# A decoder layer on one core: the last FFN chunk and the first router logits placed ahead of a rarely taken branch

## The edit

PE's f_turn, f_turn3(0..2), f_up, f_logits(0..2) and f_down, and ACT's parts of them, stand ahead of the branch; the matmul that spreads the flag (bad_mm) comes after f_turn and f_turn3(0), and PE's branch after f_down. The general path redoes all of it (REDO). h_x and one xn3T move from vbuf, which the general path still reads, into the places of w2e for experts 6 and 7, whose loads wait for f_y and r_lg. PE's f_rank(0) comes behind both halves of f_down and the branch; DVE's place(0) moves behind chunk_norm of chunk 3. The side items of chunk 2 end at step 203 at the latest, instead of 206. Where the flag's wait stood for DVE, POOL's iotas wait for settled.

```diff
--- before.py
+++ after.py
@@ -73,6 +73,23 @@
 
 def ffn_items(q):
     return [("ft", q, k) for k in range(KD)] + [("fu", q, f) for f in range(NF1)] + [("fd", q, t) for t in range(TPC)]
+
+
+def redo_jobs():
+
+    first = [item for q in range(AHEAD) for item in ffn_items(q)]
+    routing = [item for q in range(AHEAD) for item in (("t3", q, 0), ("t3", q, 1), ("lg", q, 0))]
+    return first + routing + ffn_items(AHEAD)
+
+
+REDO = redo_jobs()
+
+
+def redo_reads(n):
+
+    return sum(kind in ("ft", "fu", "t3") or (kind == "fd" and q < AHEAD) for kind, q, _ in REDO[:n])
+
+
 VALUES_AT = ((0, 2), (2, 7), (7, MT))
 
 
@@ -94,7 +111,7 @@
             steps[k].append(item)
     for u in range(NQ * NG - 1):
         steps[MT * (u + 1) + 3].append(("ct", u, 0))
-    for q, (first, last) in enumerate(((141, 161), (164, 187), (188, 207))):
+    for q, (first, last) in enumerate(((141, 161), (164, 187), (188, 204))):
         free = [k for k in range(first, last) if not steps[k]]
         items = ffn_items(q)
         for n, item in enumerate(items):
@@ -252,8 +269,8 @@
         hT = [pbuf[:, 2 + b, :].rearrange("p (f n) -> p f n", f=NF) for b in range(2)]
 
         vx = vbuf[:, 0:MT * NH * VW].rearrange("p (t n) -> p t n", t=MT)
-        h_x = vbuf[:, 0:NF1 * QC].rearrange("p (f n) -> p f n", f=NF1)
-        xn3T = [x.rearrange("p (k n) -> p k n", k=KD) for x in (vbuf[:, 2048:3072], duo[:, 4096:5120])]
+        h_x = arena[:, 12288:14336].rearrange("p (f n) -> p f n", f=NF1)
+        xn3T = [x.rearrange("p (k n) -> p k n", k=KD) for x in (arena[:, 14336:15360], duo[:, 4096:5120])]
         lg, lmean, scan = (duo[:, c:c + n].rearrange("p (t e) -> p t e", e=E) for c, n in ((0, NT * E), (128, NT * E), (256, 2 * 20 * E)))
         lmax, top = duo[:, 576:576 + NT], duo[:, 592:592 + NT]
         xgT = [vbuf[:, 2560 + 256 * b:2816 + 256 * b].rearrange("p (k n) -> p k n", k=KD) for b in range(2)]
@@ -323,7 +340,7 @@
         m_ld = sem("m_ld"); m_mm = sem("m_mm"); m_max = sem("m_max"); m_exp = sem("m_exp"); m_tr = sem("m_tr")
         m_pT = sem("m_pT"); m_pv = sem("m_pv"); m_out = sem("m_out"); m_red = sem("m_red")
         b2_added = sem("b2_added"); res_kept = sem("res_kept")
-        m_res = sem("m_res"); redo_made = sem("redo_made"); redo_read = sem("redo_read"); redo_done = sem("redo_done"); redo_own = sem("redo_own")
+        m_res = sem("m_res"); redo_made = sem("redo_made"); redo_read = sem("redo_read"); redo_done = sem("redo_done"); redo_own = sem("redo_own"); settled = sem("settled")
         ks_ok = sem("ks_ok"); m_q = sem("m_q")
 
         f_tr = sem("f_tr"); f_xT = sem("f_xT"); f_h = sem("f_h"); f_relu = sem("f_relu"); f_y = sem("f_y"); f_res = sem("f_res")
@@ -441,6 +458,7 @@
                 sp.wait_ge(m_out, NT * NH + 1)
                 sp.dma_start(res[:, 0:AHEAD * TPC, :], res_keep.rearrange("(t p) n -> p t n", p=P)[:, 0:AHEAD * TPC, :]).then_inc(m_res, 16)
                 sp.wait_ge(redo_done, AHEAD)
+                sp.wait_ge(redo_made, len(REDO))
 
             sp.wait_ge(c_mm, 2 * STEPS)
             sp.wait_ge(c_xo, NQ * NG)
@@ -457,10 +475,12 @@
                 sp.dma_start(w2e[:, e, :].rearrange("p (f n) -> p f n", f=NF),
                              a["w2"][e].rearrange("(f p) n -> p f n", f=NF)).then_inc(ld_w2e, 16)
 
-            for e in range(E - 1):
+            for e in range(E - 2):
                 w2(e)
             sp.wait_ge(f_y, 2)
-            w2(E - 1)
+            sp.wait_ge(r_lg, TPC * AHEAD)
+            for e in (E - 2, E - 1):
+                w2(e)
             for q in range(NQ):
                 sp.wait_ge(row_st[q], 32)
             sp.dma_start(b2e, a["b2"].partition_broadcast(P)).then_inc(ld_b2e, 16)
@@ -526,7 +546,7 @@
             pool.tensor_tensor(res[:, :, :], res[:, :, :], b2_b.unsqueeze(1).to_broadcast([P, NT, D]), ALU.add).then_inc(b2_added, 1)
 
 
-            pool.wait_ge(f_h, 1)
+            pool.wait_ge(settled, 1)
 
             for dst, pattern, first, per_row in ((revi[:, :], [[-1, E]], E, 0), (bl_i, [[1, 24]], 0, 0), (tile_i, [[1, NT]], 0, 0),
                                                  (lane, [[1, P]], 0, 0), (pad_row, [[1, 1]], T, 1), (own_row, [[1, 1]], 0, 1)):
@@ -676,7 +696,7 @@
                     mm = pe.matmul(bank(b), v_s[:, kt, :], pbuf[:, i % 4, h * QC:h * QC + QC], start=(kt == first), stop=(kt == last))
                 return mm
 
-            def ffn(item, b):
+            def ffn(item, b, col=0):
                 kind, q, part = item
                 if kind == "ft":
                     for t in range(TPC):
@@ -686,7 +706,7 @@
                         mm = pe.matmul(bank(b), w1_x[:, c, part * P:part * P + P], xT[0][:, c, :], start=(c == 0), stop=(c == KD - 1))
                 else:
                     for f in range(NF1):
-                        mm = pe.matmul(bank(b, D), h_f[:, f, part * P:part * P + P], w2_x[:, f, :], start=(f == 0), stop=(f == NF1 - 1))
+                        mm = pe.matmul(psum[:, b, col:col + D], h_f[:, f, part * P:part * P + P], w2_x[:, f, :], start=(f == 0), stop=(f == NF1 - 1))
                 return mm
 
             def side(item):
@@ -821,8 +841,88 @@
             side(("ct", NQ * NG - 1, 0))
 
 
+            def f_turn():
+                pe.wait_ge(c_exp, 2 * STEPS)
+                pe.wait_ge(c_xo, NQ * NG)
+                for c in range(KD):
+                    for t in range(TPC):
+                        mm = pe.transpose(bank(c)[:, t * P:t * P + P], xo[:, AHEAD * TPC + t, c * P:c * P + P], ident[:, :])
+                    mm.then_inc(f_tr, 1)
+
+            def f_up():
+                pe.wait_ge(f_xT, 2)
+                for f in range(NF1):
+                    if f >= 3:
+                        pe.wait_ge(f_relu, f - 2)
+                    for c in range(KD):
+                        mm = pe.matmul(bank(2 + f % 3), w1_x[:, c, f * P:f * P + P], xT[1][:, c, :], start=(c == 0), stop=(c == KD - 1))
+                    mm.then_inc(f_h, 1)
+
+            def f_down(h):
+                if h == 0:
+                    pe.wait_ge(f_relu, NF1)
+                    pe.wait_ge(r_xT, 2 * AHEAD)
+                for t in (2 * h, 2 * h + 1):
+                    for f in range(NF1):
+                        mm = pe.matmul(psum[:, 6 + h, (t % 2) * D:(t % 2) * D + D], h_x[:, f, t * P:t * P + P], w2_x[:, f, :],
+                                       start=(f == 0), stop=(f == NF1 - 1))
+                mm.then_inc(f_y, 1)
+
+            def turn3_half(q, h, b):
+                for t in (2 * h, 2 * h + 1):
+                    for c in range(KD):
+                        mm = pe.transpose(psum[:, b + h, (2 * c + t % 2) * P:(2 * c + t % 2) * P + P],
+                                          res[:, q * TPC + t, c * P:c * P + P], ident[:, :])
+                return mm
+
+            def logits_of(q, t):
+                for c in range(KD):
+                    mm = pe.matmul(psum[:, 5, (q * TPC + t) * E:(q * TPC + t + 1) * E], xn3T[q % 2][:, c, t * P:t * P + P], wr[:, c, :],
+                                   start=(c == 0), stop=(c == KD - 1))
+                return mm
+
+            def f_turn3(q):
+                if q < AHEAD:
+                    pe.wait_ge(xn3_ok, q + 1)
+                if q >= 2:
+                    pe.wait_ge(r_xT, 2 * (q - 1))
+                for h in range(2):
+                    if q == AHEAD:
+                        pe.wait_ge(f_res, h + 1)
+                    turn3_half(q, h, turn3_banks[q % 2]).then_inc(r_tr, 1)
+
+            def f_logits(q):
+                if q == AHEAD:
+                    pe.wait_ge(r_used, 1)
+                for t in range(TPC):
+                    if t % 2 == 0:
+                        pe.wait_ge(r_xT, 2 * q + t // 2 + 1)
+                    logits_of(q, t).then_inc(r_lg, 1)
+
+            def f_rank(g):
+                t0, t1 = GROUPS[g]
+                n = (t1 - t0) * E
+                pe.wait_ge(r_one, g + 1)
+                if g:
+                    pe.wait_ge(r_used, g)
+                o_g = oneh[:, t0:t1, :].rearrange("p t e -> p (t e)")
+                pe.matmul(psum[:, 5, P:P + n], tri[:, :], o_g, start=True, stop=True)
+                pe.matmul(psum[:, 5, P + n:P + 2 * n], ones[:, :], o_g, start=True, stop=True).then_inc(r_rank, 1)
+
+            f_turn()
+            f_turn3(0)
             pe.wait_ge(bad_ok, 1)
-            pe.matmul(psum[:, 7, 0:1], ones[:, :], small[:, 0:1], start=True, stop=True).then_inc(bad_mm, 1)
+            pe.matmul(psum[:, 5, 0:1], ones[:, :], small[:, 0:1], start=True, stop=True).then_inc(bad_mm, 1)
+            f_up()
+            f_turn3(1)
+            pe.wait_ge(flag_ok, 1)
+            f_logits(0)
+            f_turn3(2)
+            f_logits(1)
+            f_logits(2)
+            f_down(0)
+            f_down(1)
+
             pe.wait_ge(flag_ok, 1)
             with pe.If(pe.value_load(again[0:1, 0:1], min_val=0, max_val=P) > 0):
                 with pe.Fori(0, NH) as h:
```

(196 more changed lines are left out.)

## The program it belongs to

```python
x = x + attn(layernorm(x))                     # cosine/sine scores, softmax, values, out
# cross attention over 1601 context rows, 16 heads of 16, then its FFN:
out = softmax(q @ k.T * scale) @ v
x = x + relu(out @ W1 + b1) @ W2 + b2          # 256 -> 512 -> 256
# experts:
xn = layernorm(x)
logits = xn @ Wr + br
idx, gates = argmax(logits), max(softmax(logits))
x = x + sum_e mask_e * gates * (gelu(xn @ W1[e] + b1[e]) @ W2[e] + b2[e])
```

## Baseline

| | before |
|---|---|
| median of 3 runs | 880.41 us (876.75 to 881.28) |
| the profiled execution | 876.23 us |
| its span | 874.4 us |
| mean granted TensorE clock | 0.969 |
| busy: PE, ACT, DVE, POOL | 802.5 (92%), 563.1 (64%), 308.0 (35%), 117.6 (13%) us |

### Profiler output for the unedited kernel

One profiled execution on the slowest core, in us unless ns is written; L12 is line 12 of the kernel. 1 busy time (PEld: TensorE's weight loads), 2 busy tenths in 40 slices (PEclk: granted clock), 3 DMA queues, 4 the chain that ended last, 5 costly groups with the idle time before them and its releaser, 6 DMA issues. The chain is left out here.

```text
span 874.4 us, 13162 instructions
## 1 busy us (share of the span) xinstructions
PE 802.5 (92%) x4815; PEld 378.3 (43%) x4841; DVE 308.0 (35%) x786; ACT 563.1 (64%) x817; POOL 117.6 (13%) x93
## 2 busy tenths in 40 slices
PE   4999998899999999999999999999959379999995
PEld 2555543222222222222222232232337279999995
DVE  6936785321211342122252013121131843333332
ACT  1888323689899987989889888889722123333332
POOL 0233920000000000000021000000000023333332
PEclk9999999999999999999999999999979679999998
DMA  9000126550000000300003900000039921111110
GB/s 269 7 0 1 76 39 106 179 97 1 1 1 1 1 1 28 70 1 1 1 1 55 330 1 1 2 1 1 1 106 368 324 70 55 45 54 51 52 49 22
DMA packets 34520, 53.96 MB, mean 62 GB/s; under 512 B 3228, under 2 KB 26912, under 8 KB 34336
## 3 DMA queue, kind: packets, MB, share of 16 engines
q1 hardware_dynamic: 29632, 40.15, 16.7%
q0 software_dynamic: 3696, 12.46, 4.3%
q10 hardware_dynamic: 1136, 0.60, 0.3%
HBM read 37.33 MB, written 16.52 MB: 62 GB/s over the span
## 5 line engine op out<-in xcount | busy, mean ns | idle before, releaser
L1155 ACT ACTIVATE arena<-psum 128x1024 f32<-128x1024 f32 (+1 forms) x416 | 391.8, 1040 | 44.3 <-PE psum L792 44.2
L806 PE MATMUL psum<-arena,vbuf 128*17 128x512 f32 (+1 forms) x1664 | 219.3, 599 | 2.3 <-DVE w1e L1468 1.2
L792 PE MATMUL psum<-w1e,arena 64*128 64x512 f16 (+1 forms) x832 | 130.7, 384 | 4.6 <-ACT arena L1155 2.0
L1221 ACT ACTIVATE pbuf<-psum,duo 128x128 f32<-128x128 f32 x176 | 47.9, 384 | 103.6 <-PE psum L963 103.6
L792 PEld LDWEIGHTS psum<-w1e,arena 64*128 64x128 f16 (+1 forms) x832 | 29.5, 95 | 147.8 <-ACT arena L1155 95.2
L650 PE MATMUL psum<-w1e 128*128 128x512 f16 (+1 forms) x359 | 89.5, 380 | 3.7 <-DVE duo L1370 1.3
L963 PEld LDWEIGHTS psum<-vbuf,duo 128*128 128x128 f32 x704 | 84.3, 197 | 1.0
L963 PE MATMUL psum<-vbuf,duo 128*128 128x128 f32 x704 | 84.6, 280 | 0.0
L973 PE MATMUL psum<-arena,pbuf 128*128 x336 | 76.0, 379 | 0.0
L973 PEld LDWEIGHTS psum<-arena,pbuf 128*128 128x128 f32 x336 | 62.2, 190 | 7.6
L650 PEld LDWEIGHTS psum<-w1e 128*128 128x128 f16 (+1 forms) x384 | 34.7, 98 | 67.9 <-issue 25.8
(11 more groups left out here) (236 smaller groups left out, 736.2 us busy)
## 6 DMA issues: line engine op xcount, KB each, us to landing
w1e<-in_w SPq DMA_DIRECT2D x2, 4096.0 KB, 19.6
arena<-in_w SPq DMA_DIRECT2D x8, 1024.0 KB, 13.0
w1e<-q_parts SPq DMA_DIRECT2D x32, 128.0 KB, 4.8
arena<-k_parts SPq DMA_DIRECT2D x32, 100.1 KB, 6.6
res<-in_x SPq DMA_DIRECT2D x4, 512.0 KB, 12.4
q_parts<-duo SPq DMA_DIRECT2D x8, 256.0 KB, 2.3
q_whole<-duo SPq DMA_DIRECT2D x4, 512.0 KB, 7.0
res_keep<-res SPq DMA_DIRECT2D x1, 2048.0 KB, 13.5
```

The costliest lines, as they stand in the source:

```text
L792: mm = pe.matmul(bank(2 * (i % 3) + e, QC, n), kst[half, HP * g + hf, t * P:t * P + n], qst[c % 2][half, HP * g + hf, :], start=True, stop ...
L806: mm = pe.matmul(psum[32 * h:32 * h + VW, O_CROSS, :], vx[0:n, t, hh * VW:(hh + 1) * VW], p_x[(2 * k + h // 2) % 6][0:n, (h % 2) * QC:(h % ...
L1155: act.activation(p_x[i % 6][0:n, :], psum[0:n, 2 * (i % 3):2 * (i % 3) + 2, :].rearrange("p b n -> p (b n)"), ACT.Exp, scale=SCORE).then_i ...
L1221: ins = act.activation(hT[j][:, f, :], psum[:, 2 * j + f // 4, (f % 4) * P:(f % 4) * P + P], ACT.Gelu, bias=b1b[j][:, f:f + 1])
```

## On the chip

New time over old: 0.9945, so faster.

| | before | after |
|---|---|---|
| median | 878.06 us (875.39 to 881.45, 14 runs) | 873.97 us (872.55 to 874.67, 14 runs) |
| ratio, 95% interval | | 0.9945 (0.9927 to 0.9962) |
| the profiled execution | 876.23 us | 874.16 us |
| its span | 874.4 us | 872.3 us |
| busy: PE, ACT, DVE, POOL | 802.5, 563.1, 308.0, 117.6 us | 806.7, 562.7, 308.6, 116.8 us |

The kernel is 0.55% faster, 4.8 us of 878 by the ratio (4.1 us between the two medians); 5.2 us were forecast. The two profiled executions are only 2.1 us apart, though, and the executions of the kernel before spread over 6.1 us, those of the changed one over 2.1 us. Both facts need an explanation beside the shift itself.

A forecast was written before the change was run, and what follows sets the result against it. Bound by PE through attention, then by PE's chunk 3, DVE's routing and the gather, weight loads close behind. Earlier chain, limited by loads, brings the first expert matmul 5.4 us sooner: 880.4 becomes 875.2 us, range 871 to 879.5.

The forecast's parts named there:

- PE's work for chunk 3: Before the branch: f_turn starts once the last rows are normalised, 8.3 us sooner; f_down ends near 670.7 instead of 678.97.
- The last attention copy: End of attention: with DVE done earlier with chunk 2, the copy that started at 642.12 starts about 2 us sooner.
- The branch would be hidden: After f_down: PE pays about 4.9 us at the branch while DVE is busy with the norm of chunk 3.
- The rival for a slower kernel: PE's code fetch behind its branch takes 15 us rather than 5 under full DMA engines: about 884 us, slower at 0.06.
- The choice of experts for the last chunk: DVE's routing after f_down: choose(1) starts near 681.8, 6.1 us sooner.
- The loads would end near 697.5: Before the expert blocks: the weight loads limit the gain, so the first expert matmul starts near 700.8 instead of 706.18, 5.4 us.
- the overlap of the gather with the loads: Before the expert blocks: the first gather, ready near 694, overlaps the tail of the weight loads, which end near 697.5.
- The loads did start a little later: At the flag: it comes about 1 us later, behind f_turn and f_turn3(0), and the weight loads start with it.
- the expert blocks keep their pace: Expert blocks to the end: pace unchanged and nothing else on the path grows, so 880.4 becomes 875.2 us.

The follow-up runs named there:

- without the four steps: The changed kernel with the side items of chunk 2 ending at step 206 again instead of 203: 874.81 us, ratio 0.9947 to the kernel before.
- The four steps alone: The kernel before with only the side items of chunk 2 ending at step 203 instead of 206: 874.46 us, ratio 0.9954.

## Looking back

### Why the forecast of the time held while two of its terms did not

The main cause of the measured 0.55%: the chain from the last attention rows through chunk 3's FFN and the routing to the first gather became 5.3 us shorter. The gather is issued 115.4 instead of 120.7 us after a common event in the two traces, DVE's copy of the last attention rows but one. Of these 5.3 us the two profiled executions keep 2.8 at the first expert matmul (123.8 instead of 126.6), because the gather, which now runs beside the weight loads, took 6.70 us instead of 3.52.

The rest of the gain is bookkeeping over executions. Of 49 timed executions of the kernel before, 19 had a mean clock of 0.967 or more and took 876.1 us on average, 30 had 0.965 or less and took 880.5. The changed kernel took 873.8 on average, at 0.965 as at 0.966 and 0.967. So 876.1 - 873.8 = 2.4 us (876.14 and 873.75 unrounded) stand against the quicker executions, near the 2.1 us between the two profiled ones, and 30/49 x 4.3 = 2.6 us against the slower ones, which have no counterpart in the changed kernel. The sum, 5.0 us, is the difference of the two averages and so proves nothing by itself.

Why the slower ones are gone is not shown. It would fit that the gather now waits for the DMA engines anyway, so that a chain that is up to some 3 us slower costs nothing: with the flag's matmul put first, the clock fell for some 10 us instead of 7, the gather was issued at 119.0 instead of 115.4, and the rows came at 122.5 instead of 122.1, but there the loads had also started 2.2 us sooner. The rival is that the change altered how long the clock falls. No trace of the changed kernel with the long fall decides between the two.

Point by point:

- PE's work for chunk 3 no longer waits for the flag and the branch; forecast 8.3 us sooner. Right: f_turn starts 8.0 us sooner after the common event. With the placement ahead of the branch but without the four steps the kernel took 874.81 us, ratio 0.9947.
- The last attention copy would start 2 us sooner, since DVE was still normalising chunk 2. The mechanism is right, the term was mis-sized: 1.24 us. Without side items the last steps are paced by ACT's exp instead of PE (ACT runs its last eight exps without a gap, and PE waits 0.7 us for ACT before the last values matmuls), so the last values matmul itself ends 0.8 us later.
- The branch would be hidden behind DVE's norm of chunk 3. Right: PE stands 3.47 us there, is back at 675.77, and DVE needs its result at 678.35 only. The rival for a slower kernel, 15 us at the branch under full DMA engines, did not come.
- The choice of experts for the last chunk, choose(1), would start 6.1 us sooner. Nearly right: 5.6 us. PE reached the end of f_down 7.6 us sooner, not 8.3. (The forecast's own terms, 670.7 + 12.3 - 1.4, give 681.6, not the stated 681.8.)
- The loads would end near 697.5 and the first expert matmul start near 700.8, 5.4 us sooner. This step failed. The matmul came at 704.29, 2.8 us sooner after the common event. The chain was ready, but the gather took 6.70 us to PE instead of 3.52: the overlap of the gather with the loads, which the forecast named, was priced too low. DMA stays above 1.0 busy until 700. The loads did start a little later, as forecast (the first store to x_rows 0.5 us later after the common event, about 1 us forecast). But the forecast moved the row store of chunk 3 earlier and forgot what hangs on it: the 1 MB load of b2e, issued when the rows are stored, went out at 690.78 instead of 696.80, ahead of the gather and right behind the last w2e load. At the 350 to 400 GB/s of these stretches 1 MB is 2.6 to 3 us, about the distance from 697.5 to 700; that is an estimate, as no run moved this load alone. That the loads held up the gather is shown: with 3.5 MB less to load it took 3.51 us again, and with the flag's matmul first, which starts the loads 2.2 us sooner, 3.54 us.
- That the expert blocks keep their pace: right, 168.2 us from the first expert matmul to the end before and 168.0 after.
- Left out of the forecast: the clock. The forecast was read from one execution of the kernel before, 876.23 us long, in which the clock fell for some 3 us at the start of f_down, and it was set against a median of 880.4 us over three executions (878.1 over fourteen). In an execution of 881.04 us, of the kernel before with 3.5 MB less to load, it fell for some 10 us there, and f_turn to the end of f_down took 30.9 us instead of 27.2. The step from 2.8 us in the traces to 4.8 us by the ratio goes with this. So the size came out near the forecast (5.4 us by its terms, 5.2 in its total) because one term was too large and another was missing, and that is luck.

Two statements of the Trainium skill bear on this. DMA: Bandwidth & Descriptors, "Queues, rings and completion order", says that each DMA engine takes turns between the queues it has work for, packet by packet; that the gather, on POOL's queue, nearly doubled its time beside the loads on SP's, 3.5 to 6.7 us, is in line with it. TensorE: Matmul & The Clock Gate, "Part 1", gives the gate two levels, set by how busy PE has been; every stretch here is at 0.50 or 1.00 or a mix of both. That the clock also fell where the profile shows PE busy without a break means that the busy figure of the profile alone does not tell the level.

The two parts of the change do not add. The four steps alone took 874.46 us, ratio 0.9954: their flag comes earlier, so the loads and the chain move together, and the first expert matmul comes 2.9 us sooner. The move ahead of the branch alone makes the flag 2.5 us later, and so the loads; its first expert matmul comes only 1.1 us sooner, though the gather is issued 4.4 us sooner, as the gather then takes 7.56 us. Both together end at 2.8 us.

Still open: why the length of the clock's fall is what it is in a given execution, and why 10 of 12 executions of the kernel with the four steps alone had the higher clock, against 19 of 49 of the kernel before. Part of what the four steps alone gained goes with that share: among the executions of the higher clock they gave 1.7 us (874.4 beside 876.1), among those of the lower 3.2 (877.3, two executions, beside 880.5). The runs show the link between clock and time; nothing here set the clock by itself.

### What to carry to other kernels

Before a chain is shortened, list every transfer that starts from it or ends beside it: here the flag started the loads, and the row store released one more load just ahead of the gather. When two limits lie within 3 us of each other, two changes that each give 4 us can give 5 together. And one profile is one draw: sort the timed executions by granted clock before a difference of 0.5% is explained from a single pair of traces.

### What the runs showed of the hardware

- The TensorE clock fell from 1.00 to 0.50 during unbroken PE work, late in or just behind the 128x8 logits matmuls, for some 3 us (before), 7 us (after) and 10 us (before and after with less to load, and with the flag's matmul first). Between an execution with 3 us of it and one with 10 us, 3.1 us had come up by the first expert matmul; the two groups of executions of the kernel before lie 4.3 us apart.
- PE stood 5.14 us at its branch in the kernel before and 4.66 us with the four steps alone, both with some 0.2 us of waiting for the flag in it, and 3.47 us in the changed kernel, where the flag had long been there. DVE stood 1.59, 1.59 and 1.58 us. In the changed kernel the DMA engines were full (share 1.10 in 672 to 676), and PE's branch was not longer for it; without the four steps it was 3.01 us.
- An indirect gather took 3.5 us from its issue to PE where the loads had ended or were about to, and 6.7 to 7.6 us where the DMA engines were still full of them.
